# Row maxima and mixed output handled for twice as many heads at once in an eight-core macaron block

## The chip, the cores and the metric

The kernel runs on all 8 cores of one Trainium2 chip, one sequence of 512 tokens on each, with no exchange between cores. The metric is the device time in microseconds of the slowest core.

## The reference

Each core computes, for `x` of 512 x 128, a feed-forward block, an attention layer and the same feed-forward block again:

```
x = x + 0.5 * ffn(layernorm(x))
x = x + attention(layernorm(x))      # 16 heads of 64, causal, rotary
x = x + 0.5 * ffn(layernorm(x))

ffn: nodes[-1] = input; for cell c in 0..5:
  q, k, v = scaled (nodes[..] @ We + be), from up to five nodes back
  s = (q@Wq)_h (k@Wk)_h^T / 4                   # 8 heads of 16, 512 x 512 each
  o = concat_h( softmax(s) (v@Wv)_h ) @ Wo
  nodes[c] = act_w[c] * o + q
out = layernorm(nodes[5]) * ln_g + ln_b
```

The change is in the two feed-forward blocks. Wq and Wk are large there, so the row maximum has to be taken off before the exponential.

## The kernel before

The order of all work is written out by hand; engines wait for each other on semaphores only, and each engine works through its own list in order. A feed-forward block handles, for each of 6 cells, four blocks of 128 queries: 24 stages (`t`), named by `t = 4c + r`. A stage has four slots (`n`), each of two heads; one head of a slot is an item. `R = 4`, `N = 96` slots.

For a slot, in this order over time:

- TensorE forms the scores of each head, 128 queries by 512 keys (`scores`, L378), into one of two banks, VectorE takes the negated row maximum (`maxima`, L598) into `neg_max`. A score waits until the maximum of the item two before it is out of its bank.
- GpSimd splits the maxima into two bf16 parts (`split`, L716 and L720) and TensorE turns them from a column into rows (`turn`, L386), `TURN_LAG = 2` slots after the scores. ScalarE copies the rows into the free rows 96 onward of `queries` (`place_neg`, L523), repeated for each head. The key tiles hold a fixed pattern of ones in those rows that picks each head's own rows.
- `EXP_LAG = 3` slots after the scores TensorE forms the shifted scores (`shifted`, L398), keys by queries, with the maximum already subtracted by the extra rows; k = 0 goes to one bank and k = 1 to the other, and each waits until the exponential of the item two before it has been taken. k = 0 also waits for the slot's `neg_placed`. ScalarE takes the exponential (`exp`, L515) into `probs`.
- After two slots a group of four heads is complete. TensorE mixes it with the values (`mix`, L411), 16 products that also give the sums, in a bank of its own; ScalarE copies the result (`mixed_out`, L530); TensorE transposes it to tokens (job "tokens", L421); VectorE takes the reciprocal of the sums and multiplies (L607, L610). Two groups make a stage, whose 128 x 128 result is turned back (job "heads", L428, copied at L536), and projected (job "node", L435 and L437, copied at L539). Then the query projection of stage t + 4 follows (job "q", L441): ScalarE copies it (L545), VectorE takes the remainder (L616), GpSimd splits it (L730, L733), and six DMAs on SP's queue put the parts into `queries` (L802). Keys (job "k", L446) go the same way once a cell; values (job "v", L452) are copied by ScalarE (L556).
- "q", "k" and "v" share the bank `project`, "tokens", "heads" and "node" the bank `work`. `claim` lets a job wait on TensorE until the previous user's result has been read.

`schedule` lays these jobs on positions (a position is the time of one slot, in three thirds). Mixings and all that follows them lie `EXP_LAG` positions behind the scores: position `4t + 2(g+1) + EXP_LAG` for group g, tokens 4 thirds on, heads 7, node 9, q 12 thirds after that of the last group. "k" of cell c lies at position `16(c-1) + EXP_LAG` plus 6 thirds; "v" of cell c at third `3 * 16c + V_AT`, which has no `EXP_LAG` in it, but for cell 1, whose values come from the node that cell 0 has just made: v(1) lies behind it, and the mixings of stage 4 wait for it and catch up, two of them in one position.

In a position TensorE issues: score 0, jobs of third 0, shifted 0, score 1, turn, shifted 1, jobs of thirds 1 and 2, mixings. ScalarE: jobs 0, exp 0, jobs 1, place, exp 1, mixed copies, jobs 2. VectorE: maximum 0, jobs 0, maximum 1, jobs 1 and 2. GpSimd: split, then jobs.

Of the kernel before, what the change touches and what calls it, by code (L numbers as in the profile page):

```python
# [48 lines left out]
SHIFT_ROWS = 2 * HU  # L49
# [4 lines left out]
EXP_LAG = 3  # L54


TOKENS0_AT = 4
# [154 lines left out]
def schedule(fold):  # L212

    end = N + EXP_LAG + 10  # L220
    jobs = [[[], [], []] for _ in range(end)]
    mixes = [[] for _ in range(end)]

    def at(third, kind, i):

        jobs[third // 3][third % 3].append((kind, i))

    cell_slots = R * SLOTS
    for t in range(1, R):
        at(Q1_AT + Q1_STEP * (t - 1), "q", t)  # L230
    if fold:
        for c in range(1, CELLS):
            fold_at = FOLD_AT + 3 * (SLOTS * (c - 1) + EXP_LAG) if c > 1 else 1
            at(fold_at, "fold", c)
            at(fold_at + 2, "fold_node", c)

    values_at = 3 * (cell_slots + EXP_LAG) + NODE_AT + 1
    at(values_at, "v", 1)
    mixed_at = []
    for t in range(STAGES):  # L240
        for g in range(GROUPS):
            position = t * SLOTS + (g + 1) * GROUP_SLOTS + EXP_LAG
            if t >= R:
                position = max(position, values_at // 3 + 1, mixed_at[-2] + 1)
            mixed_at.append(position)
            mixes[position].append(GROUPS * t + g)
            at(3 * position + (TOKENS0_AT if g < GROUPS - 1 else TOKENS_AT), "tokens", GROUPS * t + g)
        at(3 * position + HEADS_AT, "heads", t)
        at(3 * position + NODE_AT, "node", t)
        if t + R < STAGES:  # L250
            at(3 * position + Q_AT, "q", t + R)
        else:
            out_at = max(3 * position + NODE_AT + 1, 3 * (N + EXP_LAG) + OUT_AT)
            at(out_at, "out", t + R - STAGES)
            at(max(out_at + 1, 3 * (N + EXP_LAG) + SUM_AT), "sum", t + R - STAGES)
    for c in range(CELLS):
        if c != 1:
            at(3 * c * cell_slots + V_AT, "v", c)
        if c >= 1:
            at(3 * ((c - 1) * cell_slots + EXP_LAG) + K_AT, "k", c)  # L260
    return jobs, mixes


def ffn(nc, name, sh, x_in=None, x_out=None, vectors=None, cells=None, load_ahead=None):
# [4 lines left out]
    with ExitStack() as ctx:  # L269
# [13 lines left out]
        neg_max = [sb(f"neg_max{p}", [P, 2]) for p in range(4)]  # L283
        neg_parts = [sb(f"neg_parts{p}", [P, CS, 2, HU], BF16) for p in range(4)]
        mixed = [sb(f"mixed{g}", [P, RB]) for g in range(2)]
        inv_sums = [sb(f"inv_sums{g}", [P, CS, GROUP]) for g in range(2)]
        tok_heads = [sb(f"tok_heads{p}", [P, CS, GROUPS, GROUP, DH]) for p in range(2)]
# [19 lines left out]
        mix_out = mix_bank[:, 0, 0:RB]  # L307
# [34 lines left out]
        block = ctx.enter_context(nc.Block())  # L342

# [16 lines left out]
        def _(pe):  # L360
# [20 lines left out]
            def turn(n):  # L381

                pe.wait_ge(neg_split, n + 1)
                wait(pe, neg_placed, n)
                for q in range(CS):
                    mm = pe.matmul(neg_rows[:, q * P:(q + 1) * P],  # L386
                                   neg_parts[n % 4][:, q, :, :].rearrange("p a h -> p (a h)"), sh.ident_h[:, :],
                                   start=True, stop=True)
                mm.then_inc(neg_turned, 1)
# [12 lines left out]

            def mix(g):

                c = g // GROUPS // R
                pe.wait_ge(exp_done, 2 * GROUP_SLOTS * (g + 1))
                pe.wait_ge(v_ready, c + 1)
                wait(pe, mixed_ready, g)
                for j in range(CH):
                    for h in range(GROUP):  # L410
                        mm = pe.matmul(mix_out[32 * h:32 * h + 32, :],  # L411
                                       values[c % 2][:, j, GROUP * (g % GROUPS) + h, :], probs[g % CHAIN][:, h, j, :],
                                       start=(j == 0), stop=(j == CH - 1), skip_group_check=True)
                mm.then_inc(mix_done, 1)

            def job(kind, i):
                if kind == "tokens":
                    claim("work", divided, i + 1)
                    pe.wait_ge(mixed_ready, i + 1)
                    for q in range(CS):  # L420
                        mm = pe.transpose(work_bank[:, 0, q * P:(q + 1) * P], mixed[i % 2][:, q * P:(q + 1) * P],  # L421
                                          sh.ident[:, :])
                    mm.then_inc(mix_turned, 1)
                elif kind == "heads":
                    claim("work", heads_ready, i + 1)
                    pe.wait_ge(divided, GROUPS * (i + 1))
                    for q in range(CS):
                        mm = pe.transpose(work_bank[:, 0, q * P:(q + 1) * P],  # L428
                                          tok_heads[i % 2][:, q, :, :, :].rearrange("p g h d -> p (g h d)"),
                                          sh.ident[:, :])  # L430
                    mm.then_inc(heads_turned, 1)
# [28 lines left out]
                elif kind == "out":  # L460

                    pe.wait_ge(max_done, 2 * N)
                    pe.wait_ge(neg_placed, N)
# [21 lines left out]
            for p in range(POSITIONS):  # L485
# [8 lines left out]
                if 0 <= p - TURN_LAG < N:  # L494
                    turn(p - TURN_LAG)
# [10 lines left out]
        def _(act):  # L506
# [11 lines left out]
            def place_neg(n):  # L518
                t, s = divmod(n, SLOTS)
                act.wait_ge(neg_turned, n + 1)  # L520

                wait(act, shifted_ready, 2 * SLOTS * (t - R + 1))
                act.activation(queries[t % R][SHIFT_AT:SHIFT_AT + SHIFT_ROWS, s * HU:(s + 1) * HU, :],  # L523
                               neg_rows.unsqueeze(1).broadcast_to([SHIFT_ROWS, HU, RB]), ACT.Copy)\
                    .then_inc(neg_placed, 1)

            def mixed_out(g):
                act.wait_ge(mix_done, g + 1)
                wait(act, mix_turned, g - 1)
                act.activation(mixed[g % 2][:, :], mix_out, ACT.Copy).then_inc(mixed_ready, 1)  # L530
# [43 lines left out]
            for p in range(POSITIONS):  # L574
# [6 lines left out]
                if 0 <= p - TURN_LAG < N:  # L581
# [9 lines left out]
        def _(dve):  # L591
            def maxima(n, k):
                item = 2 * n + k
                if k == 0:

                    wait(dve, neg_split, n - 3)
                dve.wait_ge(scores_ready, item + 1)
                dve.tensor_reduce(neg_max[n % 4][:, k:k + 1], score_bank[:, item % SCORE_BANKS, :], AX.X, ALU.max,  # L598
                                  negate=True).then_inc(max_done, 1)

            def job(kind, i):
                if kind == "tokens":
                    t, g = divmod(i, GROUPS)
                    turned = work.rearrange("p (q h d) -> p q h d", q=CS, h=GROUP)
# [4 lines left out]
                    wait(dve, heads_turned, t - 1)  # L609
                    dve.tensor_tensor(out=tok_heads[t % 2][:, :, g, :, :], in0=turned[:, :, :, 0:DH],  # L610
                                      in1=inv_sums[i % 2][:, :, :].unsqueeze(3).broadcast_to([P, CS, GROUP, DH]),
# [98 lines left out]
        def _(pool):  # L710
            def split(n):

                m, parts = neg_max[n % 4], neg_parts[n % 4]
                pool.wait_ge(max_done, 2 * n + 2)
                wait(pool, neg_turned, n - 3)
                pool.tensor_tensor(out=parts[:, :, 0, :], in0=m[:, :].rearrange("p (q h) -> p q h", q=CS),  # L716
                                   in1=sh.zero[:, 0:2].rearrange("p (q h) -> p q h", q=CS), op=ALU.add)\
                    .then_inc(neg_step, 1)
                pool.wait_ge(neg_step, n + 1)
                pool.tensor_tensor(out=parts[:, :, 1, :], in0=m[:, :].rearrange("p (q h) -> p q h", q=CS),  # L720
                                   in1=parts[:, :, 0, :], op=ALU.subtract).then_inc(neg_split, 1)
# [21 lines left out]
            if fold is not None:  # L743
# [3 lines left out]
                rows = head_rows[:, :].rearrange("r (s h) -> r h s", h=HU)  # L747
# [8 lines left out]
                pool.wait_ge(const_zeroed, SHIFT_ROWS + 2)  # L756
# [5 lines left out]
                for p in range(R):  # L762
                    pool.wait_ge(const_zeroed, SHIFT_ROWS + 3 + p)
                    pool.memset(queries[p][TERM_ROWS:ROWS, :, :], 0.0).then_inc(const_zeroed, 1)
                pool.wait_ge(const_zeroed, SHIFT_ROWS + 3 + R)
# [8 lines left out]
            for p in range(POSITIONS):  # L774
                if p < N:
                    split(p)
# [570 lines left out]
```

## Time and profile before

| | |
|---|---|
| time, median of 3 runs | 644.92 us (644.74 to 645.19) |
| span of the profiled execution, slowest core | 642.0 us (cores 638.9 to 642.0) |
| PE busy | 556.3 us, 87% |
| ACT busy | 453.8 us, 71% |
| DVE busy | 416.3 us, 65% |
| POOL busy | 195.5 us, 30% |
| mean granted TensorE clock, cores 0 to 7 | 0.951 to 0.964 |

The profiled execution is the one whose span stands in the second row; the time of a run has about 2.9 us more around it. The span holds the first feed-forward block (about 26 to 270 us), the attention layer, and the second block (from about 409 us). "Busy" counts an engine's instructions, not its waits; a TensorE that is busy is not one at its peak.

### The profile page before, as it was taken

Reading aid. Unit: us, or ns where it says so; the run is one execution under the profiler, and the core shown is the slowest. Engines: PE = TensorE matmul, PEld = TensorE weight load, DVE = VectorE, ACT = ScalarE, POOL = GpSimd, SP = SyncE. Lnnn points to the kernel's source line nnn. Section 1 sums busy time; section 2 is a strip of 40 time slices with the busy share of each in tenths; the row PEclk is TensorE's granted clock in tenths of the full one; section 3 lists DMA queues with packets and bytes.
Section 4 is the critical chain, followed back from the end, with each engine's and each line's share of the span. In section 5 each row is a group of like instructions: output and inputs, shape, how many; then the busy total and the mean of one; then the engine's idle time right before and its main releaser. Section 6 shows DMA issues by size and latency. Waiting matters only on the chain. (4 is left out here: it accounts for less than half of the span.)

```text
span 642.0 us, 22067 instructions; the slowest of 8 cores (638.9 to 642.0 us)
## 1 busy us (share of the span) xinstructions
PE 556.3 (87%) x6496; PEld 362.7 (57%) x6496; DVE 416.3 (65%) x894; ACT 453.8 (71%) x1047; POOL 195.5 (30%) x557
## 2 busy tenths in 40 slices
PE   4399989999999998388999883499989999999994
PEld 2347656666666666124556551256666666666663
DVE  4257657777767774539878752267667777777763
ACT  3067768888888888345577552178878888888884
POOL 6222232332423221056445100332322324242210
PEclk9999999999999999687999997579999999999997
DMA  2533460221413110011111000430221513131100
GB/s 60 101 87 74 136 182 19 50 54 28 73 24 72 25 28 2 1 47 49 38 45 47 10 2 12 64 73 20 60 38 24 73 23 78 27 73 28 23 11 18
DMA packets 57039, 30.42 MB, mean 47 GB/s; under 512 B 43744, under 2 KB 54112, under 8 KB 56800
## 3 DMA queue, kind: packets, MB, share of 16 engines
q1 hardware_dynamic: 56928, 29.02, 21.5%
q8 instruction: 60, 0.98, 0.7%
q14 instruction: 51, 0.42, 0.3%
HBM read 6.18 MB, written 0.26 MB: 10 GB/s over the span
## 5 line engine op out<-in xcount | busy, mean ns | idle before, releaser
L598 DVE TENSOR_REDUCE ffn_neg_max<-ffn_score 128x1 f32<-128x512 f32 x384 | 256.4, 687 | 110.7 <-PE ffn_score L378 109.9
L515 ACT ACTIVATE ffn_probs<-ffn_shifted 128x512 f32<-128x512 f32 x384 | 228.8, 596 | 19.2 <-PE ffn_shifted L398 12.6
L378 PE MATMUL ffn_score<-keys,queries 96*128 96x512 bf16 x384 | 152.2, 397 | 20.3 <-DMA keys<-ffn_k_parts 20.0
L398 PE MATMUL ffn_shifted<-queries,keys 128*128 128x128 bf16 x1536 | 152.3, 222 | 8.0 <-ACT queries L523 4.4
L398 PEld LDWEIGHTS ffn_shifted<-queries,keys 128*128 128x128 bf16 x1536 | 98.6, 98 | 50.5 <-issue 26.7
L716 POOL TENSOR_TENSOR ffn_neg_parts<-ffn_neg_max,zero 128x2 bf16<-128x2 f32 x192 | 37.5, 196 | 277.4 <-DVE ffn_neg_max L598 277.4
L411 PE MATMUL ffn_mix<-ffn_probs,values 128*32 128x128 f32 x3072 | 104.1, 276 | 2.5 <-ACT ffn_mixed L530 1.2
L411 PEld LDWEIGHTS ffn_mix<-ffn_probs,values 128*32 128x32 f32 x3072 | 79.3, 110 | 14.6 <-issue 8.2
L523 ACT ACTIVATE queries<-ffn_neg 4x256 bf16<-4x256 f32 x192 | 72.4, 377 | 7.1 <-PE ffn_neg L386 2.1
L378 PEld LDWEIGHTS ffn_score<-keys,queries 96*128 96x128 bf16 x384 | 38.2, 100 | 44.8 <-issue 42.1
L720 POOL TENSOR_TENSOR ffn_neg_parts<-ffn_neg_max,ffn_neg_parts 128x2 bf16<-128x2 f32 x192 | 37.4, 195 | 27.9 <-POOL ffn_neg_parts L716 0.6
L386 PEld LDWEIGHTS ffn_neg<-ident_h,ffn_neg_parts 128*4 128x4 bf16 x192 | 15.4, 80 | 51.8 <-issue 51.4
L386 PE MATMUL ffn_neg<-ident_h,ffn_neg_parts 128*4 128x128 bf16 x192 | 42.1, 219 | 0.0
L1245 DVE TENSOR_REDUCE a_neg_max<-a_score 128x2 f32<-128x256 f32 (+3 forms) x32 | 25.6, 822 | 20.0 <-PE a_score L1024 19.7
L530 ACT ACTIVATE ffn_mixed<-ffn_mix 128x128 f32<-128x128 f32 x96 | 26.4, 275 | 15.8 <-PE ffn_mix L411 14.3
L1165 ACT ACTIVATE a_probs<-a_score,a_neg_max 128x128 f32<-128x128 f32 (+3 forms) x64 | 33.1, 533 | 5.1 <-DVE a_neg_max L1245 4.3
L545 ACT ACTIVATE ffn_q_parts<-ffn_project,folded 128x128 bf16<-128x128 f32 x48 | 17.4, 363 | 25.7 <-PE ffn_project L441 25.7
L730 POOL TENSOR_TENSOR ffn_q_parts<-ffn_q_left,zero 128x128 bf16<-128x128 f32 x48 | 20.4, 426 | 44.6 <-DVE ffn_q_left L616 44.1
L610 DVE TENSOR_TENSOR ffn_tok_heads<-ffn_work,ffn_inv_sums 128x64 f32<-128x64 f32 x96 | 21.6, 225 | 17.2 <-DVE ffn_inv_sums L607 16.5
L421 PE MATMUL ffn_work<-ident,ffn_mixed 128*128 128x128 f32 x96 | 27.0, 281 | 4.4 <-DVE ffn_tok_heads L610 2.2
L1020 PE MATMUL a_score<-a_k_rot,a_q_rot 64*128 64x128 f32 (+3 forms) x128 | 24.7, 484 | 6.8 <-ACT a_probs L1165 4.8
L539 ACT ACTIVATE ffn_nodes<-ffn_work,folded 128x128 f32<-128x128 f32 x48 | 17.6, 368 | 16.4 <-PE ffn_work L437 16.4
(135 smaller groups left out, 722.0 us busy)
## 6 DMA issues: line engine op xcount, KB each, us to landing
queries<-ffn_q_parts SPq DMA_DIRECT2D x288, 32.0 KB, 2.1
keys<-ffn_k_parts SPq DMA_DIRECT2D x72, 128.0 KB, 3.9
fold_given<-in_cells SPq DMA_DIRECT2D x6, 513.5 KB, 5.7
aw_weights<-in_attention_weights SPq DMA_DIRECT2D x1, 2048.0 KB, 11.7
a_q_swap<-a_q_raw SPq DMA_DIRECT2D x28, 64.0 KB, 2.0
a_k_swap<-a_k_raw SPq DMA_DIRECT2D x28, 64.0 KB, 2.0
aw_tables<-in_rope SPq DMA_DIRECT2D x1, 512.0 KB, 13.5
x<-in_x SPq DMA_DIRECT2D x1, 256.0 KB, 3.8
```

Of the source, the lines that this page charges most:

```text
L378: pe.matmul(score_bank[:, item % SCORE_BANKS, :], queries[t % R][0:TERM_ROWS, h, q * P:(q + 1) * P], keys[c % 2][0:TERM_ROWS, h, :], start ...
L386: mm = pe.matmul(neg_rows[:, q * P:(q + 1) * P], neg_parts[n % 4][:, q, :, :].rearrange("p a h -> p (a h)"), sh.ident_h[:, :], start=True, ...
L398: mm = pe.matmul(shifted_bank[:, k, at * RB:(at + 1) * RB], keys[t // R % 2][:, h, j * P:(j + 1) * P], queries[t % R][:, h, :], start=True ...
L411: mm = pe.matmul(mix_out[32 * h:32 * h + 32, :], values[c % 2][:, j, GROUP * (g % GROUPS) + h, :], probs[g % CHAIN][:, h, j, :], start=(j ...
L421: mm = pe.transpose(work_bank[:, 0, q * P:(q + 1) * P], mixed[i % 2][:, q * P:(q + 1) * P], sh.ident[:, :])
L515: act.activation(probs[g % CHAIN][:, h, j:j + count, :].rearrange("p j q -> p (j q)"), shifted_bank[:, k, :], ACT.Exp).then_inc(exp_done, 1)
L523: act.activation(queries[t % R][SHIFT_AT:SHIFT_AT + SHIFT_ROWS, s * HU:(s + 1) * HU, :], neg_rows.unsqueeze(1).broadcast_to([SHIFT_ROWS, H ...
L530: act.activation(mixed[g % 2][:, :], mix_out, ACT.Copy).then_inc(mixed_ready, 1)
L598: dve.tensor_reduce(neg_max[n % 4][:, k:k + 1], score_bank[:, item % SCORE_BANKS, :], AX.X, ALU.max, negate=True).then_inc(max_done, 1)
L716: pool.tensor_tensor(out=parts[:, :, 0, :], in0=m[:, :].rearrange("p (q h) -> p q h", q=CS), in1=sh.zero[:, 0:2].rearrange("p (q h) -> p q ...
L720: pool.tensor_tensor(out=parts[:, :, 1, :], in0=m[:, :].rearrange("p (q h) -> p q h", q=CS), in1=parts[:, :, 0, :], op=ALU.subtract).then_ ...
L1165: last = act.activation(probs[par][:, a, P_AT[i]:P_AT[i] + (i + 1) * P], score_pair[(n + g) % 2][:, a, col:col + (i + 1) * P], ACT.Exp, bi ...
```

## The change

Four heads' maxima are split, turned and placed at once, in every second slot; the exponentials lie four slots behind the scores. The mixed output of both groups of a stage stands in one bank and is copied, transposed and divided at once.

```diff
-SHIFT_ROWS = 2 * HU
+SHIFT_ROWS = 2 * GROUP
-EXP_LAG = 3
+EXP_LAG = 4
-TOKENS0_AT = 4
 TOKENS_AT = 4
 # schedule
-            at(3 * position + (TOKENS0_AT if g < GROUPS - 1 else TOKENS_AT), "tokens", GROUPS * t + g)
+        at(3 * position + TOKENS_AT, "tokens", t)
 # tiles
-        mixed = [sb(f"mixed{g}", [P, RB]) for g in range(2)]
+        mixed = [sb(f"mixed{p}", [P, GROUPS, RB]) for p in range(2)]
-        mix_out = mix_bank[:, 0, 0:RB]
+        mix_out = mix_bank[:, 0, 0:GROUPS * RB]
+        def turn_group(p):
+            n = p - TURN_LAG
+            return n // GROUP_SLOTS if 0 <= n < N and n % GROUP_SLOTS == GROUP_SLOTS - 1 else None
 # TensorE
+            def turn(g):
+                pe.wait_ge(neg_split, g + 1)
+                wait(pe, neg_placed, g)
+                pe.matmul(neg_rows, neg_parts[g % 4][:, :, :].rearrange("p a h -> p (a h)"), sh.ident_h[:, :],
+                          start=True, stop=True).then_inc(neg_turned, 1)
 # shifted
-                if k == 0:
-                    pe.wait_ge(neg_placed, n + 1)
+                if n % GROUP_SLOTS == 0 and k == 0:
+                    pe.wait_ge(neg_placed, n // GROUP_SLOTS + 1)
 # mix
-                wait(pe, mixed_ready, g)
+                if g % GROUPS == 0:
+                    wait(pe, mixed_ready, g // GROUPS)
 # tokens
-                    for q in range(CS):
-                        mm = pe.transpose(work_bank[:, 0, q * P:(q + 1) * P], mixed[i % 2][:, q * P:(q + 1) * P],
-                                          sh.ident[:, :])
+                    for g in range(GROUPS):
+                        mm = pe.transpose(work_bank[:, 0, g * P:(g + 1) * P], mixed[i % 2][:, g, :], sh.ident[:, :])
 # ScalarE
+                act.activation(queries[t % R][SHIFT_AT:SHIFT_AT + SHIFT_ROWS, half * GROUP:(half + 1) * GROUP, :],
+                               neg_rows.unsqueeze(1).broadcast_to([SHIFT_ROWS, GROUP, RB]), ACT.Copy)\
+                    .then_inc(neg_placed, 1)
...
-                if 0 <= p - TURN_LAG < N:
-                    place_neg(p - TURN_LAG)
+                if turn_group(p) is not None:
+                    place_neg(turn_group(p))
...
                 for g in mixes[p]:
-                    mixed_out(g)
+                    if g % GROUPS == GROUPS - 1:
+                        mixed_out(g // GROUPS)
 # GpSimd
-                for n in range(SHIFT_ROWS):
-                    pool.affine_select(out=rows[:, n % HU, :], in_=rows[:, n % HU, :], compare_op=ALU.not_equal,
-                                       fill=1.0, base=-n, pattern=[[0, SLOTS]], channel_multiplier=1)\
+                for n in range(2):
+                    pool.affine_select(out=rows, in_=rows, compare_op=ALU.not_equal, fill=1.0, base=-GROUP * n,
+                                       pattern=[[0, GROUPS], [-1, GROUP]], channel_multiplier=1)\
...
-                if p < N:
-                    split(p)
+                if p < N and p % GROUP_SLOTS == GROUP_SLOTS - 1:
+                    split(p // GROUP_SLOTS)
```

A slot with an odd number p = 2g + 3 holds the turn and the place of group g; the exponentials of that group's first slot lie at 2g + 4. The mixings lie at even positions, 4t + 6 and 4t + 8; "v" of cells 2 to 5 stays at positions 32, 48, 64 and 80, and the query projections, before at 31, 47, 63 and 79, come to lie at those positions too.

## Rows read from the trace of the kernel before

**Rows 1.** The page, costliest groups: line, engine, tiles | busy us, mean ns | idle before
```profile
L598 DVE TENSOR_REDUCE ffn_neg_max<-ffn_score 128x1 f32<-128x512 f32 x384 | 256.4, 687 | 110.7 <-PE ffn_score L378 109.9
...
L523 ACT ACTIVATE queries<-ffn_neg 4x256 bf16<-4x256 f32 x192 | 72.4, 377 | 7.1 <-PE ffn_neg L386 2.1
```

**Rows 2.** The chain of waits, second block, mixings that close a stage: start us, us, what
```profile
455.27 1.01 PE ffn_mix L411 x32
...
476.63 1.01 PE ffn_mix L411 x32
...
485.08 1.01 PE ffn_mix L411 x32
...
493.95 1.01 PE ffn_mix L411 x32
```

**Rows 3.** Timeline of TensorE, one stage: start us, us, line, what
```profile
606.80 1.08 PE L411 MATMUL ffn_mix<-ffn_probs,values 128*32 128x128 f32 x32
607.81 0.39 PE L378 MATMUL ffn_score<-keys,queries 96*128 96x512 bf16 x1
608.04 0.39 PE L398 MATMUL ffn_shifted<-queries,keys 128*128 128x128 bf16 x4
...
608.73 0.40 PE L398 MATMUL ffn_shifted<-queries,keys 128*128 128x128 bf16 x4
...
609.15 0.38 PE L378 MATMUL ffn_score<-keys,queries 96*128 96x512 bf16 x1
609.67 0.38 PE L398 MATMUL ffn_shifted<-queries,keys 128*128 128x128 bf16 x4
...
610.58 0.28 PE L428 MATMUL ffn_work<-ident,ffn_tok_heads 128*128 128x128 f32 x1
610.95 1.08 PE L411 MATMUL ffn_mix<-ffn_probs,values 128*32 128x128 f32 x32
...
612.63 0.39 PE L398 MATMUL ffn_shifted<-queries,keys 128*128 128x128 bf16 x4
...
614.29 0.38 PE L398 MATMUL ffn_shifted<-queries,keys 128*128 128x128 bf16 x4 [0.25 <-ACT queries L523]
...
615.30 1.08 PE L411 MATMUL ffn_mix<-ffn_probs,values 128*32 128x128 f32 x32
```

**Rows 4.** Timeline of ScalarE, the same stage
```profile
608.06 0.28 ACT L530 ACTIVATE ffn_mixed<-ffn_mix 128x128 f32<-128x128 f32 x1
608.52 0.60 ACT L515 ACTIVATE ffn_probs<-ffn_shifted 128x512 f32<-128x512 f32 x1 [0.19 <-PE ffn_shifted L398]
609.15 0.38 ACT L523 ACTIVATE queries<-ffn_neg 4x256 bf16<-4x256 f32 x1
609.55 1.25 ACT L515 ACTIVATE ffn_probs<-ffn_shifted 128x512 f32<-128x512 f32 x2
...
613.77 0.38 ACT L523 ACTIVATE queries<-ffn_neg 4x256 bf16<-4x256 f32 x1
```

**Rows 5.** The chain of waits, where the second block begins to fill
```profile
410.24 0.38 ACT ffn_q_parts L545
...
411.20 2.05 PE ffn_project L452 x8
```

**Rows 6.** Timelines of TensorE and ScalarE, a value projection in the first block
```profile
113.44 1.06 PE L452 MATMUL ffn_project<-folded,ffn_nodes 128*128 128x128 f32 x8
114.33 0.38 PE L378 MATMUL ffn_score<-keys,queries 96*128 96x512 bf16 x1
...
114.64 0.60 ACT L556 ACTIVATE values<-ffn_project 128x512 f32<-128x512 f32 x1
115.14 0.59 ACT L515 ACTIVATE ffn_probs<-ffn_shifted 128x512 f32<-128x512 f32 x1
```

**Rows 7.** Timeline of GpSimd, the program's first microseconds
```profile
1.74 0.18 POOL L749 TENSOR_SCALAR_AFFINE_SELECT ffn_head_rows<-ffn_head_rows 32x4 bf16<-32x4 bf16 x1 [0.19 <-POOL ffn_head_rows L749]
```

**Rows 8.** The page, DMA issues: out<-in, engine, op, count, KB each, us to landing
```profile
queries<-ffn_q_parts SPq DMA_DIRECT2D x288, 32.0 KB, 2.1
```

More of the change, by code:

```diff
@@ L282, in ffn @@
         probs = [sb(f"probs{g}", [P, GROUP, CH, RB]) for g in range(CHAIN)]
-        neg_max = [sb(f"neg_max{p}", [P, 2]) for p in range(4)]
-        neg_parts = [sb(f"neg_parts{p}", [P, CS, 2, HU], BF16) for p in range(4)]
-        mixed = [sb(f"mixed{g}", [P, RB]) for g in range(2)]
-        inv_sums = [sb(f"inv_sums{g}", [P, CS, GROUP]) for g in range(2)]
-        tok_heads = [sb(f"tok_heads{p}", [P, CS, GROUPS, GROUP, DH]) for p in range(2)]
+        neg_max = [sb(f"neg_max{p}", [P, GROUP]) for p in range(4)]
+        neg_parts = [sb(f"neg_parts{p}", [P, 2, GROUP], BF16) for p in range(4)]
+        mixed = [sb(f"mixed{p}", [P, GROUPS, RB]) for p in range(2)]
+        inv_sums = [sb(f"inv_sums{p}", [P, GROUPS, GROUP]) for p in range(2)]
+        tok_heads = [sb(f"tok_heads{p}", [P, GROUPS, GROUP, DH]) for p in range(2)]
         heads_out = sb("heads_out", [P, RB])
@@ L425, in job @@
                     claim("work", heads_ready, i + 1)
[L426 to L431, printed above, removed]
+                    pe.transpose(work, tok_heads[i % 2][:, :, :, :].rearrange("p g h d -> p (g h d)"),
+                                 sh.ident[:, :]).then_inc(heads_turned, 1)
                 elif kind == "node":
@@ L462, in job @@
                     pe.wait_ge(max_done, 2 * N)
[L463 removed]
+                    pe.wait_ge(neg_placed, N // GROUP_SLOTS)
                     pe.wait_ge(*read["project"])
@@ L493, in _ @@
                     scores(p, 1)
-                if 0 <= p - TURN_LAG < N:
-                    turn(p - TURN_LAG)
+                if turn_group(p) is not None:
+                    turn(turn_group(p))
                 if 0 <= p - EXP_LAG < N:
@@ L516, in exp, with place_neg, mixed_out @@
                                shifted_bank[:, k, :], ACT.Exp).then_inc(exp_done, 1)
-            def place_neg(n):
-                t, s = divmod(n, SLOTS)
-                act.wait_ge(neg_turned, n + 1)
+            def place_neg(g):
+                t, half = divmod(g, GROUPS)
+                act.wait_ge(neg_turned, g + 1)
                 wait(act, shifted_ready, 2 * SLOTS * (t - R + 1))
-                act.activation(queries[t % R][SHIFT_AT:SHIFT_AT + SHIFT_ROWS, s * HU:(s + 1) * HU, :],
-                               neg_rows.unsqueeze(1).broadcast_to([SHIFT_ROWS, HU, RB]), ACT.Copy)\
+                act.activation(queries[t % R][SHIFT_AT:SHIFT_AT + SHIFT_ROWS, half * GROUP:(half + 1) * GROUP, :],
+                               neg_rows.unsqueeze(1).broadcast_to([SHIFT_ROWS, GROUP, RB]), ACT.Copy)\
                     .then_inc(neg_placed, 1)
[L527 to L530, printed above, removed]
+            def mixed_out(t):
+                act.wait_ge(mix_done, GROUPS * (t + 1))
+                wait(act, mix_turned, t - 1)
+                act.activation(mixed[t % 2][:, :, :], mix_out.rearrange("p (g q) -> p g q", g=GROUPS), ACT.Copy)\
+                    .then_inc(mixed_ready, 1)
             def job(kind, i):
@@ L580, in _ @@
                     job(*j)
-                if 0 <= p - TURN_LAG < N:
-                    place_neg(p - TURN_LAG)
+                if turn_group(p) is not None:
+                    place_neg(turn_group(p))
                 if 0 <= p - EXP_LAG < N:
@@ L602, in job @@
                 if kind == "tokens":
-                    t, g = divmod(i, GROUPS)
-                    turned = work.rearrange("p (q h d) -> p q h d", q=CS, h=GROUP)
+                    turned = work_bank[:, 0, 0:GROUPS * P].rearrange("p (g h d) -> p g h d", g=GROUPS, h=GROUP)
                     dve.wait_ge(mix_turned, i + 1)
```

50 lines of the change are left out of this document (21 added, 29 removed).

## Prediction, made before the changed kernel ran

> **What bounds the kernel now.** First the page by groups, for what the touched instructions cost and how often they run [rows 1]. Then the chain of waits through the second feed-forward block: its rows are almost all TensorE, and the second mixing of each stage (L411) returns every 8.5 to 8.9 us [rows 2]. Then TensorE and ScalarE in order of time over one such stage [rows 3, 4], because a share of 87% doesn't tell who waits for whom.
>
> I call the four slots of a stage A, B, C, D, counted from behind the stage's second mixing. D ends with that mixing, B with the first one of the next group. In every slot TensorE issues a score (S), the first shifted product (F0), a score, a turn (T), the second shifted product (F1); ScalarE issues exp (E0), place (P), exp (E1). A has in addition the token transpose, B the head transpose, C the node product before F0, D the next query projection before F0. In [rows 3] M at 606.80 closes a D, the slot A starts at 607.81, B at 609.15, the next M's stand at 610.95 (B) and 615.30 (D): 8.50 us.
>
> TensorE is nearly always issuing, but not free. In B its F0 would follow the score of 609.15 after some 0.22 us, at 609.37; it starts at 609.67. ScalarE shows why: P started at 609.15, ended at 609.53, and F0 follows 0.14 us later, so P's start plus 0.52 [rows 3, 4]. The same at F0 614.29 behind P of 613.77. So twice in a stage the path runs F0, E0, P, F0 of the next slot: A: F0 608.04, E0 608.52, P 609.15, F0 609.67; C: F0 612.63, P 613.77, F0 614.29. Where a query projection stands between D's score and F0, it covers the wait in D and costs about what the wait costs.
>
> **The change part by part.** *Turns.* 192 turns become 96, in A and C only. F0 to F1 with a turn takes 0.69 us (608.04 to 608.73); two plain steps of 0.22 to 0.23 would take 0.45; so a turn costs TensorE 0.24, and 0.48 us a stage is taken away.
>
> *Places.* 192 of 4x256 become 96 of 8x512. 256 elements take 0.377 us [rows 1], a copy of 128 takes 0.28 (608.06), of 512 0.60 (114.64) [rows 4, 6]: about 0.83 ns an element, and 4 partitions cost what the line through 128 gives, so I take 0.59, 0.21 more. Bounds: 0.38 (if only rows of 256 were paid) and 0.69 (a 512 copy plus what the slowest neighbour row pays). ScalarE does 0.32 us a stage less, but each place that TensorE waits for is 0.21 longer.
>
> *Rest of the half stages*, with M at 0. Slot A: S 1.01, F0 1.24, E0 1.72, P 2.35 (606.80 to 609.15), F0(B) = P + 0.52 + 0.21 = 3.08, against 2.87 now [rows 3, 4]. Without a turn F1(B) could follow after 0.45, but it overwrites the bank that E1(A) reads: E1(A) starts at P + 0.40 + 0.21, takes 0.60, and 0.14 later F1 may start: P + 1.35, which is F0(B) + 0.62. The gain from the turn that is gone (0.69 to 0.45) is so cut to 0.07. Then the head transpose 0.23 (as between 608.73 and its follower) and M after 0.21 to 0.37 (610.58 to 610.95 is 0.37): M(B) at 4.14 to 4.30, now 4.15. M(B) to F0(C) is unchanged, 1.68. In C P starts 1.14 after F0(C) as now; F0(D) = F0(C) + 1.14 + 0.73 = 1.87, now 1.66; F1(D) again + 0.62, M(D) 0.33 later: 0.95, now 1.01 (614.29 to 615.30). Sum 4.14 to 4.30 + 1.68 + 1.87 + 0.95 = 8.64 to 8.80, against 8.50: +0.22 in the middle. 14 of the 23 intervals of a block are of this kind: **+3.1 us** a block, bounds -0.1 x 14 (place 0.38, no bank wait) and +0.3 x 14.
>
> The 3 intervals that hold a key projection in B: it stands between the score and F0 there and hides the longer place as it hides the present one: 0, within 0.1 each.
>
> *A value projection meets a query projection.* v(c) is laid at slot 16c, third 2, by a constant; everything that carries EXP_LAG moves one slot against it. Now that slot is an A, the query projection stood one slot before. Afterwards it is a D, the slot in which the query projection stands too, and both use the project bank. The claim makes v wait until VectorE has read q's result. Once, at the start of the second block, the trace shows this wait: the query copy starts at 410.24, v at 411.20, 0.96 later [rows 5]. In D the copy of q is queued behind E1(C) (start F0(C) + 1.75; the next activation starts 0.50 after one of 512, as 114.64 to 115.14 [rows 6]): F0(C) + 2.25, so v at 3.21, and M behind it after v's 0.89 (113.44 to the score of 114.33 [rows 6]), at 4.10 instead of 2.82: +1.28. Behind TensorE's v stands M(D), and for M(D) wait ScalarE's copy of the mixed output and, behind that, the values copy: copy at M + 1.26 (606.80 to 608.06), 0.38 long as a 256-element one, values copy, then E0(A) another 0.50 later [rows 4, 6]: M + 2.16 instead of 1.72, and by the path above P and F0(B) follow: +0.44. An interval with v is so 8.72 + 1.72 = 10.44, now 8.87 (485.08 to 493.95 [rows 2]): +1.57, four times: **+6.3 us** a block. Bounds: 0.39 each (the 0.89 with nothing hidden or added, minus what is paid now: about 0) and 2.0.
>
> *Catch-up in cell 1.* From 455.27 to 476.63 two intervals take 21.36 us, 17.8 would be ordinary with k and v in them. Two mixings stand in one slot there, the second waiting for the copy of the first (1.26 + 0.28 + 0.14 = 1.68 instead of 1.01), and then two token transposes, the second waiting for VectorE's reciprocal and product of the first, by the same kind of hand-over about 1.2. With both groups in one bank and one buffer both waits go: -1.9; the longer places and the other terms give back 0.6: **-1.3 us** a block (bounds -2.5, 0).
>
> *One slot more of lag.* A block has one position more: one that only fills (two maxima at 0.69 us [rows 1], 1.4) and one that only drains (two exps and half a place, 1.5) for a full one less (2.1), and 0.3 for the doubled steps behind the last mixing: **+1.1 us** a block (0.5 to 2).
>
> *Start of the program.* Two of the four selects that mark the head rows go, 0.37 us each (0.18 and 0.19 before it [rows 7]), ahead of the key rows' fill on ScalarE and VectorE; DMAs run beside it: **-0.5 us** once (0 to -0.7).
>
> Priced at nothing: 192 fewer splits on GpSimd (two instructions each become two for four heads, 0.2 us, done long before the turn), 48 fewer reciprocals and products on VectorE (it waits 110 us for scores as it is [rows 1]), 48 fewer mixed copies on ScalarE (ScalarE then waits for F0 anyway). If ScalarE's cover went, the copy's 0.17 us would count.
>
> Sum: 2 x (3.1 + 6.3 - 1.3 + 1.1) - 0.5 = +17.9 us. The profiled span is 642.0 us; the runs' median is 644.92, 2.9 above it, which I carry over: **662.8 us**.
>
> The trace shows E0(A) starting 0.48 us behind its F0, ScalarE idle before it, and TensorE idle behind P [rows 3, 4]. The Trainium skill, Perfetto Trace Analysis, Optimizing Scalar/DVE Operations, says that larger operations help throughput where the engine is saturated, but that where these engines are not saturated and yet cause bubbles on others, breaking instructions up may let work finish sooner. By the first half the change gains, by the second it loses; ScalarE's 71% and the idle 0.48 us put this case under the second. The first half is the first rival.
>
> **Rivals.** *1, the other side: the saved work counts.* If F0 found its place done, TensorE's 0.48 us a stage would come back: 46 x 0.48 = 22 us, with the v term left 642.0 - 22 + 12.6 + 2.2 - 2.6 - 0.5, that is 631.7 of span, **634.6** (622 if v costs nothing either). It decides where the place ends earlier than 609.23 in [rows 3, 4] terms, 0.14 before 609.37. It ends at 609.53 now and gets longer; ScalarE would have to run one slot further ahead, and E0's dependence on F0 forbids it. For it: TensorE's 87% and ScalarE's saved 0.5 us a stage. Chance 0.12.
> *2, v doesn't collide to its full price*, since the wait for q falls beside ScalarE's own queue: 0 to 0.4 an interval instead of 1.57. Then 2 x (3.1 + 0.8 - 1.3 + 1.1) - 0.5 = +6.9: **651.8**. Against it: rows 5 show the same claim waiting. Chance 0.18.
> *3, queries land late.* q now has four slots until its score, not five. Six issues of about 0.6 us and 2.1 to land [rows 8] are 5.7 us behind the copy, four slots 8.5 with the copy 2.5 into them: 0.3 us to spare, and a key projection's six issues can stand before it on SP's queue. If 20 stages were 0.4 late: +8, **671**. Chance 0.08.
>
> **How the numbers follow.** Forecast 0.62, own range 656 to 668. With a part of rival 2 and of 3, 650 to 669 holds 8 in 10. A difference under 0.2% can't be told from none. Faster is rival 1 and a mix of low ends: 0.13; within 0.2% 0.04; slower 0.83.
>
> **What would show it.** Places of about 0.59 us, and behind each of them F0 0.14 us later, in B and in D, with ordinary intervals of M at 8.6 to 8.8; F1 behind E1's end; in four intervals per block v standing 0.96 behind the query copy in the same slot, and 10.4 us long; the catch-up about 20 us; first scores waiting for no queries. A place under 0.45 us, v's intervals near 9, or ordinary ones at 8.1 would make it wrong.

## The result, and the profile after

The changed kernel takes 667.25 us (median of 4 runs, 666.37 to 668.18), the kernel before beside it 644.95 us: ratio 1.0347, 95% interval 1.0324 to 1.0369. Forecast were 662.8 us, +17.9; measured are +22.3.

The page of the changed kernel first: its head, then groups (line, engine, tiles, count | busy us, mean ns | idle before, and whom for).

```profile
span 664.8 us, 20113 instructions; the slowest of 8 cores (659.6 to 664.8 us)
...
PE 543.7 (82%) x6400; PEld 359.0 (54%) x6400; DVE 407.0 (61%) x798; ACT 424.4 (64%) x903; POOL 161.1 (24%) x363
...
L597 DVE TENSOR_REDUCE ffn_neg_max<-ffn_score 128x1 f32<-128x512 f32 x384 | 256.6, 687 | 128.4 <-PE ffn_score L381 126.2
...
L520 ACT ACTIVATE queries<-ffn_neg 8x512 bf16<-8x512 f32 x96 | 56.6, 590 | 4.6 <-PE ffn_neg L388 2.0
L527 ACT ACTIVATE ffn_mixed<-ffn_mix 128x256 f32<-128x256 f32 x48 | 18.4, 384 | 47.9 <-PE ffn_mix L413 47.9
```

Every engine does less work than before (TensorE 543.7 us for 556.3, ScalarE 424.4 for 453.8), and every engine waits more. The place now takes 0.590 us, against 0.377 in [rows 1]; the forecast took 0.59. Who waits for it is in the waits of the changed kernel (us in total, times, longest); the same line of before reads 4.4 us in 9 waits.

```profile
PE ffn_shifted L398 <- ACT queries L520: 30.1, 76, 0.9
...
PE ffn_score L381 <- DMA queries<-ffn_q_parts: 3.3, 2, 3.0
```

TensorE in order of time, slowest core, from the mixing that closes one stage through an interval that holds a value projection, and into the next. It answers to [rows 3].

```profile
527.55 1.08 PE L413 MATMUL ffn_mix<-ffn_probs,values 128*32 128x128 f32 x32
...
530.63 0.38 PE L398 MATMUL ffn_shifted<-queries,keys 128*128 128x128 bf16 x4 [0.32 <-ACT queries L520]
...
531.25 0.38 PE L398 MATMUL ffn_shifted<-queries,keys 128*128 128x128 bf16 x4
...
531.71 1.08 PE L413 MATMUL ffn_mix<-ffn_probs,values 128*32 128x128 f32 x32
...
533.40 0.39 PE L398 MATMUL ffn_shifted<-queries,keys 128*128 128x128 bf16 x4
...
535.27 0.38 PE L398 MATMUL ffn_shifted<-queries,keys 128*128 128x128 bf16 x4 [0.35 <-ACT queries L520]
...
535.90 0.38 PE L398 MATMUL ffn_shifted<-queries,keys 128*128 128x128 bf16 x4
536.78 1.13 PE L449 MATMUL ffn_project<-folded,ffn_nodes 128*128 128x128 f32 x8 [0.50 <-DVE ffn_q_left L614]
537.84 1.08 PE L413 MATMUL ffn_mix<-ffn_probs,values 128*32 128x128 f32 x32
...
541.22 0.38 PE L398 MATMUL ffn_shifted<-queries,keys 128*128 128x128 bf16 x4 [0.62 <-ACT queries L520]
```

ScalarE beside it:

```profile
529.90 0.59 ACT L520 ACTIVATE queries<-ffn_neg 8x512 bf16<-8x512 f32 x1
...
534.54 0.59 ACT L520 ACTIVATE queries<-ffn_neg 8x512 bf16<-8x512 f32 x1
...
535.65 0.36 ACT L543 ACTIVATE ffn_q_parts<-ffn_project,folded 128x128 bf16<-128x128 f32 x1
...
539.10 0.38 ACT L527 ACTIVATE ffn_mixed<-ffn_mix 128x256 f32<-128x256 f32 x1 [2.12 <-PE ffn_mix L413]
539.38 0.59 ACT L554 ACTIVATE values<-ffn_project 128x512 f32<-128x512 f32 x1
539.86 0.61 ACT L512 ACTIVATE ffn_probs<-ffn_shifted 128x512 f32<-128x512 f32 x1
```

In the slot names of the prediction, F0(B) starts 3.08 us behind the mixing (527.55 to 530.63), as computed, and 0.73 behind its place (529.90). F1 follows F0 after 0.62 (530.63 to 531.25, and 535.27 to 535.90), as computed: the bank wait takes back what the missing turn gave. Then v waits 0.50 us for VectorE to have read q's result (536.78), and the whole of slot D is late. Nothing but the place and v's two waits is longer in these rows.

Interval by interval, on core 2 of both kernels (all 23 intervals of the second block, mixing that closes a stage to the next): ordinary ones 8.66 us, before 8.41 to 8.51; an interval with v and the one behind it 19.3 to 19.7 together, before 17.3 (17.6 once); the catch-up 19.9, before 21.4. The last interval of a block falls to 7.39 us from 8.09. From the first to the last of them it is 210.1 us for 202.1: +8.0, where the forecast had 3.1 + 6.3 - 1.3 = +8.1; the account below shows that this agreement is partly luck. The first block's 23 intervals take 218.7 for 207.7: +11.0. The 3 us between the two blocks are a wait that the forecast had only as a rival: on this core a score waits 2.6 us for the parts of its queries in the first block's catch-up, and the clock falls behind it (windows of that core; columns: span, busy us and count of TensorE, its loads, VectorE, ScalarE, GpSimd, then granted clock, DMA share, GB/s):

```profile
85.00:90.00 5.00, 4.36 (x35) 2.87 (x33) 3.81 (x8) 3.50 (x8) 2.14 (x4) 1.00 0.84 235
90.00:95.00 5.00, 2.37 (x14) 1.61 (x13) 0.72 (x2) 2.15 (x4) 0.93 (x3) 0.79 0.85 101
95.00:100.00 5.00, 4.68 (x87) 3.46 (x86) 2.52 (x6) 2.99 (x6) 1.05 (x3) 0.87 0.19 43
```

Cores differ here: the first block is 11.0 to 13.4 us longer on five of them and 7.3 to 8.6 on the other three, whose catch-up gets shorter, as in the second block.

### The profile page after: what moved, and what is told of

Same layout as the page of the kernel before. It is cut to its first block and busy times, and to the rows that moved or that the text cites. A ratio compares the mean times of both kernels' runs of the same rounds, so it can differ in the third digit from the quotient of the medians.

```text
span 664.8 us, 20113 instructions; the slowest of 8 cores (659.6 to 664.8 us)
## 1 busy us (share of the span) xinstructions
PE 543.7 (82%) x6400; PEld 359.0 (54%) x6400; DVE 407.0 (61%) x798; ACT 424.4 (64%) x903; POOL 161.1 (24%) x363
## 5 line engine op out<-in xcount | busy, mean ns | idle before, releaser
L597 DVE TENSOR_REDUCE ffn_neg_max<-ffn_score 128x1 f32<-128x512 f32 x384 | 256.6, 687 | 128.4 <-PE ffn_score L381 126.2
L512 ACT ACTIVATE ffn_probs<-ffn_shifted 128x512 f32<-128x512 f32 x384 | 223.9, 597 | 10.9 <-PE ffn_shifted L398 3.1
L398 PEld LDWEIGHTS ffn_shifted<-queries,keys 128*128 128x128 bf16 x1536 | 100.6, 98 | 101.7 <-issue 88.2
L413 PEld LDWEIGHTS ffn_mix<-ffn_probs,values 128*32 128x32 f32 x3072 | 80.6, 111 | 13.3 <-issue 4.4
L714 POOL TENSOR_TENSOR ffn_neg_parts<-ffn_neg_max,zero 128x4 bf16<-128x4 f32 x96 | 19.1, 199 | 260.0 <-DVE ffn_neg_max L597 260.0
L520 ACT ACTIVATE queries<-ffn_neg 8x512 bf16<-8x512 f32 x96 | 56.6, 590 | 4.6 <-PE ffn_neg L388 2.0
L527 ACT ACTIVATE ffn_mixed<-ffn_mix 128x256 f32<-128x256 f32 x48 | 18.4, 384 | 47.9 <-PE ffn_mix L413 47.9
L537 ACT ACTIVATE ffn_nodes<-ffn_work,folded 128x128 f32<-128x128 f32 x48 | 17.6, 368 | 46.4 <-PE ffn_work L434 46.4
L1242 DVE TENSOR_REDUCE a_neg_max<-a_score 128x2 f32<-128x256 f32 (+3 forms) x32 | 25.5, 821 | 20.0 <-PE a_score L1021 19.9
L614 DVE SCALAR_TENSOR_TENSOR ffn_q_left<-ffn_project,folded,ffn_q_parts 128x128 f32<-128x128 f32 x48 | 16.8, 351 | 30.3 <-ACT ffn_q_parts L543 30.3
L1254 DVE TENSOR_SCALAR a_probs<-a_probs,a_inv_sums 128x128 f32<-128x128 f32 (+1 forms) x64 | 27.9, 507 | 0.9
L1034 PE MATMUL a_turn<-ident,a_probs 128*128 128x128 f32 x160 | 22.6, 282 | 0.7 <-ACT a_probs_t L1174 0.4
L438 PE MATMUL ffn_project<-ffn_nodes,folded 128*128 128x128 f32 x96 | 21.2, 305 | 2.0 <-ACT ffn_nodes L569 0.8
L717 POOL TENSOR_TENSOR ffn_neg_parts<-ffn_neg_max,ffn_neg_parts 128x4 bf16<-128x4 f32 x96 | 19.1, 199 | 13.8
## 6 DMA issues: line engine op xcount, KB each, us to landing
keys<-ffn_k_parts SPq DMA_DIRECT2D x72, 128.0 KB, 4.3
```

The source lines that it names most:

```text
L398: mm = pe.matmul(shifted_bank[:, k, at * RB:(at + 1) * RB], keys[t // R % 2][:, h, j * P:(j + 1) * P], queries[t % R][:, h, :], start=True ...
L413: mm = pe.matmul(mix_out[32 * h:32 * h + 32, at:at + RB], values[c % 2][:, j, GROUP * (g % GROUPS) + h, :], probs[g % CHAIN][:, h, j, :], ...
L438: pe.matmul(project[:, 0:RB], weights(i // R, F_Q), nodes[:, i // R, cols(i)], start=True, stop=True)\
L512: act.activation(probs[g % CHAIN][:, h, j:j + count, :].rearrange("p j q -> p (j q)"), shifted_bank[:, k, :], ACT.Exp).then_inc(exp_done, 1)
L597: dve.tensor_reduce(neg_max[g % 4][:, item % GROUP:item % GROUP + 1], score_bank[:, item % SCORE_BANKS, :], AX.X, ALU.max, negate=True).th ...
L1034: mm = pe.transpose(turn_bank[(n + x) % 2][:, at:at + P], probs[n % 2][:, a, P_AT[i] + j * P:P_AT[i] + (j + 1) * P], ident[:, :])
```

## The experiments

All are timed beside the kernel before, which gave 645.2 to 645.8 us in them.

**The value projection one slot later (e1_v_next_slot).**

```diff
-            at(3 * c * cell_slots + V_AT, "v", c)
+            at(3 * c * cell_slots + V_AT + (3 if c > 1 else 0), "v", c)
```

> The changed kernel with the value projection of cells 2 to 5 one slot later, away from the query projection. Theory (v waits for q's remainder in the shared bank, and ScalarE's values copy delays E0(A)): in the changed kernel an interval with v and the one behind it take 19.3 to 19.7 us together against 17.3 in two ordinary ones plus v before; with v in slot A they should take 9.1 + 8.7 = 17.8, so 1.6 us less eight times, 13 us: about 654 us. Rival (the extra slot of lag and the longer place cost what is seen, the place of v does not matter): within 2 us of the changed kernel's 667.3.

653.99 us, ratio 1.0123 (1.0088 to 1.0158): 13.3 us less than the changed kernel. On its slowest core the intervals that held v fall to 8.66 to 8.79 in the second block and those behind them, which hold it now, to 8.87: 17.5 to 17.7 a pair for the 17.8 expected. The chain of waits (start us, us, what) over two of its intervals, D's mixings at 511.52, 520.17 and 528.83:

```profile
511.52 1.01 PE ffn_mix L413 x32
...
515.65 1.05 PE ffn_mix L413 x32
...
520.17 1.01 PE ffn_mix L413 x32
...
524.30 1.04 PE ffn_mix L413 x32
...
528.83 1.01 PE ffn_mix L413 x32
```

8.65 and 8.66 us; the second is the one that took 10.3 in the changed kernel. The collision was worth 13.3 us, three fifths of the loss.

**The attention weights loaded late (e2_load_late).**

```diff
-                if fold is not None and p == R * SLOTS:
+                if fold is not None and p == N - SLOTS:
```

> The changed kernel with the attention weights (2.5 MB) loaded at position 92 of the first block, not at 16. Theory (the query parts of stage 6 queue behind that load on the DMA engines, and with one slot less between query projection and score the wait shows as 2.6 to 3 us of a waiting score, and as a halved TensorE clock behind it): 3 to 4 us less, 663.5 to 664.5, and no score waiting for queries near 90 us. Rival (that score waits for queries because six issues on SP's queue take long, whatever else runs): no change, the wait of 2.6 us stays.

666.56 us, ratio 1.0323 (1.0297 to 1.0349): 0.7 less, which the scatter of the runs covers. A miss, and an instructive one. The first block's catch-up does get shorter, 11.9 us for 14.3 in the interval in question (core 2), so that load did make those queries late. But scores wait for queries elsewhere now: on that core 3 times, 2.3 us. The load was one cause among others. The wait goes with the shorter way from projection to score: in the kernel before and in e4 and e6, all at lag 3, no score waits for queries on any core.

**The place in two halves (e3_place_halves).**

```diff
-                act.activation(queries[t % R][SHIFT_AT:SHIFT_AT + SHIFT_ROWS, half * GROUP:(half + 1) * GROUP, :],
-                               neg_rows.unsqueeze(1).broadcast_to([SHIFT_ROWS, GROUP, RB]), ACT.Copy)\
+                first = half * GROUP + HU * part
+                act.activation(queries[t % R][SHIFT_AT:SHIFT_AT + SHIFT_ROWS, first:first + HU, :],
+                               neg_rows.unsqueeze(1).broadcast_to([SHIFT_ROWS, HU, RB]), ACT.Copy)\
...
-                    place_neg(turn_group(p))
+                    place_neg(turn_group(p), 0)
                 if 0 <= p - EXP_LAG < N:
                     exp(p - EXP_LAG, 1)
+                if turn_group(p) is not None:
+                    place_neg(turn_group(p), 1)
```

> The changed kernel with each place cut in two copies of 8x256: the two heads of the group's first slot before E1, the other two behind E1. Turns stay at one for four heads. Theory (path F0, E0, place, F0, with the place 0.21 us longer than before and E1 pushed back by as much): F0 comes back to place start + 0.52, ordinary intervals fall from 8.66 to 8.2 to 8.4, 46 intervals, so 12 to 16 us less: 651 to 655. Rival (the place's length is hidden, the intervals are long for another reason): ordinary intervals stay at 8.66, and 0.2 us more of ScalarE work in each makes the time equal or longer, 667 or more.

659.40 us, ratio 1.0209 (1.0185 to 1.0233): 7.9 less, not 12 to 16. ScalarE in order of time, one half stage:

```profile
451.98 0.38 ACT L521 ACTIVATE queries<-ffn_neg 8x256 bf16<-8x256 f32 x1
452.38 0.60 ACT L512 ACTIVATE ffn_probs<-ffn_shifted 128x512 f32<-128x512 f32 x1
453.00 0.38 ACT L521 ACTIVATE queries<-ffn_neg 8x256 bf16<-8x256 f32 x1
```

TensorE in order of time, the whole interval:

```profile
449.63 1.08 PE L413 MATMUL ffn_mix<-ffn_probs,values 128*32 128x128 f32 x32
...
452.50 0.38 PE L398 MATMUL ffn_shifted<-queries,keys 128*128 128x128 bf16 x4
...
457.90 1.08 PE L413 MATMUL ffn_mix<-ffn_probs,values 128*32 128x128 f32 x32
```

F0 is back at place + 0.52 and at mixing + 2.87, the figures of before, and the interval is 8.27 us, inside the 8.2 to 8.4 expected. So it is the length of the place ahead of E1 that makes the ordinary intervals long. Whether it acts through F0, which waits for the place, or through F1, which waits for E1's bank, this run can't tell, as the cut shortens both; the kernel with only the lag, below, bears on that. The rest of the gain was not cashed: the intervals with v stay at 10.4 to 10.9, as their wait isn't the place, and scores now wait 2.7 to 7.1 us per core for queries (up to 4.2 in the changed kernel), which fits four shorter slots being a shorter time.

**Only the mixed output grouped (e4_mixed_only).** Schedule, copy, transposes and division of the changed kernel; maxima, turns, places and `EXP_LAG = 3` of the kernel before.

```diff
-            at(3 * position + (TOKENS0_AT if g < GROUPS - 1 else TOKENS_AT), "tokens", GROUPS * t + g)
+        at(3 * position + TOKENS_AT, "tokens", t)
...
-                wait(pe, mixed_ready, g)
+                if g % GROUPS == 0:
+                    wait(pe, mixed_ready, g // GROUPS)
...
-        mix_out = mix_bank[:, 0, 0:RB]
+        mix_out = mix_bank[:, 0, 0:GROUPS * RB]
```

> The kernel before with only the second half of the change: mixed output of a stage in one bank, copied, transposed and divided at once; maxima as before, lag 3. Theory: ordinary intervals as before (8.4 to 8.5), the catch-up of cell 1 falls from 21.4 to about 19.8 us in each block, so 3 us less than 645: about 642. Rival (the change of mixed output is part of the loss, since nothing of a stage reaches the tokens until its second mixing): 646 to 650.

639.85 us, ratio 0.9916 (0.9885 to 0.9946): faster than both kernels, by 5.8 us where 3 were expected. The catch-up falls as expected. Its two mixings now stand back to back (chain of waits, from one D over the catch-up):

```profile
445.93 1.01 PE ffn_mix L413 x32
...
449.93 1.01 PE ffn_mix L413 x32
...
454.28 1.01 PE ffn_mix L413 x32
...
464.46 1.89 PE ffn_mix L413 x64
...
469.33 1.03 PE ffn_mix L413 x32
...
473.70 1.01 PE ffn_mix L413 x32
```

454.28 to 473.70 are 19.42 us for the 21.36 of [rows 2]. What was not expected is the ordinary interval: 8.35 (445.93 to 454.28), 0.1 to 0.15 under before, all of it in the half from D's mixing to B's (4.00 for 4.06 to 4.16). Which of the parts gives it, the shorter TensorE list in C or something ahead of B's mixing, no run here separates. The last interval of each block falls too, to 7.2 us from 8.1 (7.2 to 7.5 in every kernel with the mixed output grouped, 8.1 to 8.3 with only the lag), which nobody had expected.

**Only the lag (e5_lag_only).** The kernel before with one constant changed.

```diff
-EXP_LAG = 3
+EXP_LAG = 4
```

> The kernel before with EXP_LAG = 4 and nothing else. Theory (the lag alone brings v and q into one slot and takes a slot from the query parts' way): ordinary intervals as before, 8.4 to 8.5; each of the eight v's with the interval behind it 1.6 to 1.9 us longer, 13 to 15 us; late queries 2 to 5 us: 660 to 665, and with the longer place (0.24 x 28, 7 us more) and the mixed output (5.8 less, as the run with it alone gave) the changed kernel's 667 comes out as a sum. Rival (the lag by itself costs a slot or two, the rest is the grouped turn and place): 646 to 649.

671.48 us, ratio 1.0405 (1.0382 to 1.0427): the one constant costs 26.3 us, more than the whole change. Its ordinary intervals are those of before (8.36 to 8.51 on its slowest core), its intervals with v and behind make 18.6 a pair for 17.3, eight times 1.3, 10 us, less than the 13 to 15 expected; its place is short, which fits. The largest part of the rest is late queries, beyond the 2 to 5 us expected: 7.2 to 8.9 us of waiting scores on each core, and a halved clock behind the longest.

The ordinary interval says something on the kernel before as well. Here each place is done a slot ahead of the F0 that needs it, and on no core does a row of a shifted product waiting for a place remain (4.4 to 4.8 us in 9 or 10 waits before); those waiting for an exp, that is for its bank, are 5.3 to 5.8 us. Yet the half stage is no shorter. TensorE, from a mixing that closes a stage to the next one:

```profile
466.01 1.08 PE L411 MATMUL ffn_mix<-ffn_probs,values 128*32 128x128 f32 x32
...
468.58 0.38 PE L398 MATMUL ffn_shifted<-queries,keys 128*128 128x128 bf16 x4
...
469.50 0.38 PE L398 MATMUL ffn_shifted<-queries,keys 128*128 128x128 bf16 x4
...
470.15 1.08 PE L411 MATMUL ffn_mix<-ffn_probs,values 128*32 128x128 f32 x32
```

It takes 4.14 us for the 4.15 of before, though F0 (468.58) now follows its score. F1 (469.50) still stands about 0.15 us behind the end of E1, which ScalarE starts at 468.75 behind its place of 468.35: place + 1.15, where the kernel before has place + 1.20 (609.15 to 610.35) and the changed kernel place + 1.35 (529.90 to 531.25). So the wait of F0 for the place is not what sets this half stage; the place counts because E1, whose bank F1 needs, stands behind it in ScalarE's list.

Then the late queries. TensorE in order of time, slowest core:

```profile
145.07 0.58 PE L378 MATMUL ffn_score<-keys,queries 96*128 96x512 bf16 x1 [3.15 <-DMA queries<-ffn_q_parts]
```

Windows of the same core, columns as above:

```profile
140.00:145.00 5.00, 1.92 (x22) 1.31 (x16) 1.70 (x4) 2.45 (x6) 0.58 (x3) 0.94 0.13 22
145.00:150.00 5.00, 4.92 (x48) 3.17 (x49) 1.65 (x3) 2.21 (x5) 1.20 (x4) 0.50 0.09 20
150.00:155.00 5.00, 4.95 (x66) 3.38 (x64) 3.51 (x7) 3.57 (x10) 0.78 (x4) 0.88 0.11 23
```

That interval takes 12.63 us, where before has 8.42 (core 4), and the next 11.39; that one holds a value projection, and is 10.0 to 10.1 where nothing is late. No load of weights runs there: the DMA share is 0.13 during the wait, and 0.61 in the 5 us ahead of it. Just before, SP's queue issues a key projection's six DMAs from 130.62 to 135.80 and the queries' behind them. The key's hold them back by 1.3 us at most, as the copy of these queries only ends at 134.72. More is lost in their own issues, 135.97 to 143.29: three of the six take 1.35, 2.29 and 1.64 us where 0.58 is the median, and why they do stays open. The lag and the long place don't simply add: the changed kernel, with its longer intervals, waits less for queries than this one, which fits its four slots being a longer time.

**Grouped maxima without the lag (e6_group_turn_lag3).** The turn goes one slot forward, so that the exponentials can stay where they were.

```diff
-TURN_LAG = 2
-EXP_LAG = 4
+TURN_LAG = 1
+EXP_LAG = 3
```

> The changed kernel with the turn one slot after the scores (TURN_LAG 1) and the lag back at 3: grouped maxima and grouped mixed output, but v, q and the query parts where they were before. Theory: ordinary intervals stay at 8.65 to 8.8 since the long place stays in the path, v intervals 8.9 to 9.1, no score waits for queries: mixed output alone (639.9) plus 0.3 x 38, about 11: 649 to 652. Rival (a turn so early waits for the maxima's split, about 0.3 us twice a stage more): 660 or over.

651.95 us, ratio 1.0113 (1.0074 to 1.0152), as expected. No score waits for queries on any core, ordinary intervals are 8.66, v's 9.1. The waits of its slowest core:

```profile
PE ffn_shifted L398 <- ACT queries L520: 20.1, 61, 0.7
...
ACT queries L520 <- PE ffn_neg L388: 4.6, 10, 1.5
...
PE ffn_neg L388 <- POOL ffn_neg_parts L717: 3.8, 10, 0.5
```

Against the mixed output alone it is 12.1 us slower. The two differ in the grouped maxima and in the turn, which stands one slot earlier here. Most of the difference stands in the waits for the place, 20.1 us in 61 waits for 4.5 to 4.8 us in 9, but the last two rows are waits of the early turn, and no run separates their share.

**The same with halves (e7_group_halves_lag3).** The edits of e3 and e6 together.

> As the run before (TURN_LAG 1, lag 3, all grouped), with the place cut in two copies of 8x256, the second behind E1. Theory: ordinary intervals 8.2 to 8.3 as with lag 4 and halves, against 8.35 with the mixed output alone, and nothing late: 634 to 638, faster than both kernels. Rival (the early turn's wait eats it): 640 to 650.

658.25 us, ratio 1.0198 (1.0179 to 1.0218): the rival, and more than it. The waits say where the time went:

```profile
ACT queries L521 <- PE ffn_neg L388: 21.0, 43, 1.5
...
PE ffn_neg L388 <- POOL ffn_neg_parts L720: 20.1, 44, 0.6
```

Halves make the stages before the turn shorter, and the turn, now one slot after its scores, waits about half a microsecond for GpSimd's split 44 times. The ordinary interval is 8.83, not 8.25. With the long place that wait came only 10 times. So cutting the place gave 7.9 us at lag 4 and cost 6.3 at lag 3.

**All three repairs at lag 4 (e8_halves_v_load).** The edits of e1, e2 and e3 together.

> The changed kernel (lag 4) with all three repairs at once: places in halves, the value projection one slot later, the attention weights loaded at position 92. Theory: from 659.4 with halves alone the v intervals give back 8 x 1.8 = 14, ordinary ones stay at 8.25: 645; but the shorter intervals leave the query parts, which have four slots, later still, so scores wait for queries 5 us or more per core, with a halved clock behind: 645 to 650, not under the 639.9 of the mixed output alone at lag 3. Rival (the query waits seen so far come from the big loads and the v intervals only): 636 to 640, hardly a score waiting for queries.

644.17 us, ratio 0.9961 (0.9924 to 0.9997), just under the 645 to 650 expected: the repairs bring the changed kernel back to the kernel before, or a trace below. The cores' spans spread from 635.4 to 646.6, and the scores' waits for queries from 3.2 to 13.5 us; it doesn't reach the 639.85 of the mixed output alone.

## Why the prediction came out as it did

By runs, the 22.3 us are: mixed output grouped -5.8 (e4); maxima, turns and places grouped, with the turn a slot earlier, +12.1 (e6 against e4); the lag, v apart, +2.0 (e1 against e6, which also differ in the turn's slot); v beside q +13.3 (e1). They add up to 21.6, but that they nearly add up proves nothing, as each step starts where the last one ends. The 2.0 is not clear of the scatter (652.4 to 655.4 us against 650.0 to 655.9), and another order of steps would give other shares: the lag on the kernel before cost 26.3.

- *The sum of the intervals.* +8.0 for +8.1 in the second block is partly luck. By the same intervals v cost 0.9 more than forecast; the last interval, which nobody priced, is 0.7 shorter, and catch-up and key intervals 0.4 shorter.
- *Place and bank wait.* Right in size: 0.590 us, F0 at place + 0.73, F1 at F0 + 0.62, D late by the same, F0(C) to F0(D) 1.87 (533.40 to 535.27). Ordinary intervals of 8.64 to 8.80 were forecast, 8.66 is usual. e3 shows the cause, the long place ahead of E1, by taking it away. The forecast gave most of it to F0's wait for the place and took F1's wait for the bank as what eats the turn's gain; e5 puts the weight on the bank wait, since without F0's wait the half stage stays at 4.14.
- *v meets q.* Right in mechanism, shown by e1, and undersized. From F0(C) the query copy starts at + 2.25 (535.65), as computed. But v comes 1.13 behind it, not 0.96, and the mixing 1.06 behind v, not 0.89: + 4.44 for + 4.10. Behind it the next F0(B) stands at + 3.38 (541.22), computed + 3.52, by the values copy (539.38) ahead of E0(A). Per block 7.2 us against 6.3.
- *Catch-up.* Forecast -1.3 a block; second block -1.5. In the first block the late queries turn it into a loss of 1.3 to 3.3 us on five cores (the longer of its two intervals is 14.3 us on core 2, for 12.3), while the other three gain 1.3 to 1.5 as in the second.
- *Key intervals.* Forecast 0; they are 0.1 shorter each.
- *One slot more of lag.* Forecast +1.1 a block, and undersized for the second. On core 2 the fill of the second block is 2.6 longer and its end 0.4, 3.0 together; why that fill costs so much stays open. The end of the first block is 0 longer, its fill 0.2 with the saved start in it (the first ScalarE square root starts 0.7 earlier, 7.6 for 8.3), so 0.9 without.
- *The step that failed: the queries' slack.* The forecast had 0.3 us to spare and took the wait only as a rival with 0.08. The rival came true in part beside the forecast: none of the cores of before waits for queries; all but one of the changed kernel do, 2.2 to 4.2 us, and the clock adds to it. That is the 3 us by which the first block exceeds the second on core 2. The error was to make it a case of its own, with one price for 20 late stages, and not a term with a price.
- *Not in the sum at all.* The attention layer, untouched, takes 1.3 us longer by the medians of the cores (128.0 for 126.6, from the first block's last work to the second's first; before 126.2 to 128.1, after 125.2 to 128.7). It is as much longer in e4 and e5, and hardly in the kernels with halved places. Its cause stays open.
- *The saved work counts (rival 1).* It fell for the changed kernel: all engines do less, and TensorE's own 12.6 us didn't show. Its condition was too weak as well: e5 has each place done in time, and F1 still waits for E1. With the halved place some of the saved work may show, 8.27 us for the 8.41 to 8.51 of before (e3). The Trainium skill, Perfetto Trace Analysis, Optimizing Scalar/DVE Operations, says that larger operations can help throughput where the engine is saturated, and that breaking them up may help where an engine isn't saturated but causes bubbles on others. The second half agrees with this case: breaking up the copy that TensorE waits behind gave 7.9 us (e3), though at lag 3 it cost 6.3 (e7). The first half is not tested by these runs, as ScalarE was 71% busy; the 5.8 us of the grouped mixed output (e4) came largely from waits that went, above all those of the catch-up.

## What to carry to other kernels

Ask of each grouped instruction who waits for its first part, and who waits for what stands behind it in its engine's list; if that is the engine that sets the pace, the group's length enters each round, whatever its total saves. Cutting it can give the time back, but ask then which wait ends last: here it gave 7.9 us in one schedule and cost 6.3 in another. When a lag constant moves, list what does not move with it: a job laid by an absolute slot can land beside one that shares its bank, and a transfer loses a slot of slack. Take a rest of a few tenths of slack in the sum as a price that will be paid sometimes, more so once other repairs shorten the stages.

## What the runs showed of the hardware

- A score's wait of 3.15 us for queries cost more than itself: its interval and the next were together about 5.5 us longer than where nothing is late (12.63 for 8.4 to 8.5, 11.39 for 10.0 to 10.1). In the 5 us behind it the granted clock is 0.50, the 1.2 GHz level, after 1.92 us of TensorE work in the 5 us before, and the score itself takes 0.58 us where 0.38 is usual.
- ScalarE's copies out of PSUM follow their columns: 4x256 and 8x256 took 0.377 us, 128x256 0.384, 8x512 0.590, 128x512 0.59 to 0.60; 4, 8 or 128 partitions make next to no difference.
- Six DMAs of 32 KB usually take some 4 to 5 us to issue on SP's queue (0.58 us each by the median). In the kernel with only the lag one issue took 2.29 us and six took 7.3, with a key's six just ahead of them, and the score waited 3.15 us, at a DMA share of 0.13 during the wait and 0.61 before it. Why single issues take so long, no run here shows.
